# A four-layer graph network on one core: the one-hot masks of the edges' sources made by GpSimd between its gathers

## The diff under test

VectorE no longer makes `low_hot` with one operation over a batch's 8 visits (128x1024). GpSimd makes it with 8 operations of 128x128, one after each gather: those of batch n-2 between the gathers of batch n. `low_hot` and `low` have three buffers and not two; a new semaphore, `low_ready`, tells TensorE that a batch's masks are there. GpSimd waits for the batch's keys (`key_step`), and for the counts of the batch that had the buffer before (`near_ready`). To free memory in the attention stage, `visit_row`, `tile_base` and the loads and the scaling that fill them move from the stage that makes the node tables to the one that makes the edge tables.

```diff
@@ -434,9 +433,7 @@
             sp.wait_ge(none_ready, 1)
             sp.dma_start(group_b[:], k.visit_f[0, 1:1 + NV].partition_broadcast(P)).then_inc(v_loaded, 16)
             sp.dma_start(prev_b[:], k.visit_f[0, 0:NV].partition_broadcast(P)).then_inc(v_loaded, 16)
-            sp.dma_start(tile_f[:], k.visit_f[1, 1:1 + NV].partition_broadcast(P)).then_inc(v_loaded, 16)
             sp.dma_start(k.att_row[:], k.visit_i[0:2, :].rearrange("(a i) c -> a i c", a=1)).then_inc(v_loaded, 16)
-            sp.dma_start(k.visit_row[:], k.visit_i[2:4, :].rearrange("(a i) c -> a i c", a=1)).then_inc(v_loaded, 16)
             sp.dma_start(k.start_row[:], k.start_i.rearrange("(a p) c -> a p c", a=1)).then_inc(v_loaded, 16)
             sp.dma_start(k.slots[:, SLOTS - 1, :], none[:]).then_inc(v_loaded, 16)
             for t in range(NT):
...
@@ -719,10 +715,10 @@
         rec = sb("rec_s", [P, RING, B, MW])
         hs = sb("hs", [P, RING, B, TW])
         key = sb("key", [P, 2, B], F16)
-        low = sb("low_at", [P, 2, B])
+        low = sb("low_at", [P, 3, B])
         miss = sb("miss", [P, 2, P, B], F16)
         far = sb("far", [P, 2, B, P])
-        low_hot = sb("src_low_hot", [P, 2, B, P], F16)
+        low_hot = sb("src_low_hot", [P, 3, B, P], F16)
         pair_hot = sb("pair_hot", [P, 2, B, SW], F16)
         count = sb("count_s", [P, 2, B + 1, SW], F16)
         hit = sb("hit", [P, 2, B, P])
...
@@ -760,7 +756,7 @@
                                                         sem("acc_step"))
         near_ready, count_ready, count_written = (sem("near_ready"), sem("count_ready"),
                                                   [sem("count_written0"), sem("count_written1")])
-        deg_added = sem("deg_added")
+        deg_added, low_ready = sem("deg_added"), sem("low_ready")
         iota_ready, run_start, passed = sem("iota_ready"), sem("run_start"), sem("passed")
         acc_loaded, sums_zeroed, rec_written = sem("acc_loaded"), sem("sums_zeroed"), sem("records_written")
         iota_high = sb("iota_high", [P, NT])
...
@@ -815,19 +811,34 @@
 
         @block.gpsimd
         def _(pool):
+            def low_of(n, d, u):
+
+                m = nc.gpsimd.tensor_scalar(low_hot[:, (n.o + d) % 3, u, :], k.iota_low[:],
+                                            low[:, (n.o + d) % 3, u:u + 1], None, ALU.is_equal)
+                if u == B - 1:
+                    m.then_inc(low_ready, 1)
+
             def step(n):
-                if not n.has(0):
-                    return
                 s = n.o % RING
-                pool.wait_ge(rec_loaded[s], (n.round(0) + 1) * (16 * B))
-                if n.after(RING):
-
-                    pool.wait_ge(hw_ready, n(1, 1 - RING))
-                pool.sem_inc(passed, 1)
+                later = n.has(-2)
+                if later:
+                    pool.wait_ge(key_step, n(3, -4))
+                    pool.sem_inc(passed, 1)
+                if n.has(0):
+                    pool.wait_ge(rec_loaded[s], (n.round(0) + 1) * (16 * B))
+                    if n.after(RING):
+                        pool.wait_ge(hw_ready, n(1, 1 - RING))
+                    pool.sem_inc(passed, 1)
+                if later and n.after(5):
+                    pool.wait_ge(near_ready, n(B, -4 * B))
+                    pool.sem_inc(passed, 1)
                 for u in range(B):
-                    pool.indirect_dma_start(hs[:, s, u, :], None, k.table,
-                                            bass.IndirectOffsetOnAxis(rec[:, s, u, 0:1].bitcast(U32), 0)
-                                            ).then_inc(gathered[s], 16)
+                    if n.has(0):
+                        pool.indirect_dma_start(hs[:, s, u, :], None, k.table,
+                                                bass.IndirectOffsetOnAxis(rec[:, s, u, 0:1].bitcast(U32), 0)
+                                                ).then_inc(gathered[s], 16)
+                    if later:
+                        low_of(n, -2, u)
 
             nc.gpsimd.iota(iota_high[:], [[1, NT]], base=0, channel_multiplier=0,
                            allow_small_or_imprecise_dtypes=True).then_inc(iota_ready, 1)
...
@@ -963,13 +974,14 @@
                 if i:
 
                     pe.wait_ge(count_ready, n(B, d * B + i))
-                pe.matmul(near[:, s, 0:SW], low_hot[:, s, i, :], pair_hot[:, s, i, :], start=False,
+                pe.matmul(near[:, s, 0:SW], low_hot[:, (n.o + d) % 3, i, :], pair_hot[:, s, i, :], start=False,
                           stop=True, skip_group_check=(i > 0)).then_inc(near_ready, 1)
 
             def step(n):
                 if n.has(1):
                     carries(n, 1)
                     pe.wait_ge(hot_ready, n(1, 2))
+                    pe.wait_ge(low_ready, n(1, 2))
                     counts(n, 1, 0)
                 if n.has(-2):
                     gather_sums(n, -2, 0)
...
@@ -1076,7 +1088,7 @@
                         dve.wait_ge(near_ready, n(B, B))
                     v.scalar_tensor_tensor(key[:, m], k.group_v[:, bass.ds(n(B, 2 * B), B)], -float(P), rec[:, q, :, 1],
                                            ALU.mult, ALU.add).then_inc(key_step, 1)
-                    v.scalar_tensor_tensor(low[:, m], k.group_v[:, bass.ds(n(B, 2 * B), B)], -2.0 * P, rec[:, q, :, 4],
+                    v.scalar_tensor_tensor(low[:, (n.o + 2) % 3], k.group_v[:, bass.ds(n(B, 2 * B), B)], -2.0 * P, rec[:, q, :, 4],
                                            ALU.mult, ALU.add).then_inc(key_step, 1)
                 if here:
                     dve.wait_ge(fade_step, n(4, 2))
...
@@ -1097,9 +1109,6 @@
                 if next2:
                     v.tensor_tensor(pair_hot[:, m, :, AW:SW], rec[:, q, :, 6].unsqueeze(2).to_broadcast([P, B, NT]),
                                     iota_high[:].unsqueeze(1).to_broadcast([P, B, NT]), ALU.is_equal)
-                    dve.wait_ge(key_step, n(3, 8))
-                    v.tensor_tensor(low_hot[:, m], low[:, m].unsqueeze(2).to_broadcast([P, B, P]),
-                                    k.iota_low[:].unsqueeze(1).to_broadcast([P, B, P]), ALU.is_equal)
                 if here:
 
                     dve.wait_ge(count_ready, n(B, B))
...
@@ -1729,10 +1739,12 @@
             sp.dma_start(k.w1b[:], k.w1b_in).then_inc(loaded, 16)
             sp.dma_start(k.w2[:], k.w2_in).then_inc(loaded, 16)
             sp.dma_start(k.b1[:], k.b1_in).then_inc(loaded, 16)
+            sp.dma_start(tile_f[:], k.visit_f[1, 1:1 + NV].partition_broadcast(P)).then_inc(loaded, 16)
+            sp.dma_start(k.visit_row[:], k.visit_i[2:4, :].rearrange("(a i) c -> a i c", a=1)).then_inc(loaded, 16)
 
         @block.tensor
         def _(pe):
-            pe.wait_ge(loaded, 80)
+            pe.wait_ge(loaded, 112)
             for t in range(NT):
                 pe.matmul(y_ps[:, t // 4, (t % 4) * H:(t % 4 + 1) * H], k.x_t[:, t * P:(t + 1) * P], w1a[:],
                           start=True, stop=True).then_inc(y_ready, 1)
...
@@ -1752,7 +1764,8 @@
                 step(v.tensor_copy(k.y[:, t0:t1, 1], rest[:, q % 2, 0:w]))
                 step(v.tensor_tensor(k.y[:, t0:t1, 2], rest[:, q % 2, 0:w], k.y[:, t0:t1, 1], ALU.subtract))
 
-            dve.wait_ge(loaded, 80)
+            dve.wait_ge(loaded, 112)
+            step(v.tensor_scalar(k.tile_base[:], tile_f[:], float(P), None, ALU.mult))
             step(v.tensor_copy(b2_part[:, 0], b2[:]))
             step(v.tensor_tensor(b2_rest[:], b2[:], b2_part[:, 0], ALU.subtract))
             step(v.tensor_copy(b2_part[:, 1], b2_rest[:]))
```

More of the change, by code:

```diff
@@ L411, in node_tables @@
         visit_hot = sb("visit_hot", [100, 2, NV])
-        tile_f = sb("tile_f", [P, NV])
         hundred = sb("hundred", [P, 2])
@@ L503, in _ @@
                               s_ps[:, t % 2, 0:R].unsqueeze(2)).then_inc(s_copied, 1)
-            dve.wait_ge(v_loaded, 16 * 7)
+            dve.wait_ge(v_loaded, 16 * 5)
             step(v.tensor_copy(over_row[:], k.start_row[:, :, 2]))
@@ L516, in _ @@
             step(v.tensor_copy(k.group_v[:], group_b[:]))
-            step(v.tensor_scalar(k.tile_base[:], tile_f[:], float(P), None, ALU.mult))
             dve.wait_ge(by_visit_ready, 1)
@@ L1720, in edge_tables @@
         b2_sum = sb("b2_sum", [3, H])
+        tile_f = sb("tile_f", [P, NV])
         y_ps = c.enter_context(nc.psum_tensor("y_ps", [P, 7, CW], F32))
@@ L2242, in gnn_stack_kernel @@
         k.x_t = sb("x_t", [D, NP])
-        k.visit_row = sb("visit_row", [1, 2, NV], I32)
-        k.tile_base = sb("tile_base", [P, NV])
         with ExitStack() as c0:
@@ L2297, in gnn_stack_kernel @@
             k.ones_b = sb3("ones_b", [3, P], BF16)
+            k.visit_row = sb3("visit_row", [1, 2, NV], I32)
+            k.tile_base = sb3("tile_base", [P, NV])
             edge_tables(nc, k)
```

## The program it belongs to

```python
def _gat_relation(x, src, dst, mask, N, Wr, a_src, a_dst, br):
    h = x @ Wr
    s = h @ a_src
    d = h @ a_dst
    e = jax.nn.leaky_relu(s[src] + d[dst], negative_slope=NEG_SLOPE)
    e = jnp.where(mask, e, -jnp.inf)
    m = jax.ops.segment_max(e, dst, num_segments=N)
    w = jnp.where(mask, jnp.exp(e - m[dst]), 0.0)
    denom = jax.ops.segment_sum(w, dst, num_segments=N)
    alpha = w / denom[dst]
    msg = alpha[:, None] * h[src]
    return jax.ops.segment_sum(msg, dst, num_segments=N) + br
...
agg = jax.ops.segment_sum(msg, dst, num_segments=n)
```

## Baseline

| | before |
|---|---|
| median of 3 runs | 4204.68 us |
| the profiled execution's own time | 4201.25 us |
| its span | 4199.5 us |
| TensorE matmuls busy | 2915.3 us (69%) |
| VectorE busy | 2575.9 us (61%) |
| GpSimd busy | 2419.3 us (58%) |
| ScalarE busy | 1462.9 us (35%) |

### One profiled run, no edit

The page is one execution under the profiler, slowest core; times in us unless marked ns, Lnnn a source line. Parts: engine busy times, 40 slices in busy tenths (PEclk is TensorE's granted clock), DMA queues, the critical chain, the costliest instruction groups (busy, mean ns, idle before and its releaser), DMA issues. The chain is left out here.

```text
span 4199.5 us, 76379 instructions
## 1 busy us (share of the span) xinstructions
PE 2915.3 (69%) x16134; PEld 1999.8 (48%) x16135; DVE 2575.9 (61%) x9305; ACT 1462.9 (35%) x3181; POOL 2419.3 (58%) x1836
## 2 busy tenths in 40 slices
PE   1637777777777776564678766877787777777852
PEld 1325555555555554331333325666666666666641
DVE  7149999999999998658654345444444444444422
ACT  0125555555545554330100002433333333334320
POOL 0067777777777776400000003888888888888880
PEclk9956565556556555567887777999988999999876
DMA  1364343434434347836133212555555555555543
GB/s 43 103 132 114 110 116 103 124 103 111 115 108 119 103 111 86 88 106 167 37 98 74 63 36 32 55 54 53 54 53 54 53 54 53 54 53 53 54 43 76
DMA packets 654307, 338.20 MB, mean 81 GB/s; under 512 B 437168, under 2 KB 614627, under 8 KB 653284
## 3 DMA queue, kind: packets, MB, share of 16 engines
q0 software_dynamic: 148736, 86.57, 22.1%
q1 hardware_dynamic: 487814, 143.62, 16.1%
q10 hardware_dynamic: 17568, 106.20, 6.3%
HBM read 158.05 MB, written 202.84 MB: 86 GB/s over the span
## 5 line engine op out<-in xcount | busy, mean ns | idle before, releaser
L1847 POOL DMA_INDIRECT sums<-el_rows,el_idx x816 | 1269.1, 1555 | 781.2 <-DVE el_rows L2061 532.8
L828 POOL DMA_INDIRECT at_hs<-table,at_rec_s x976 | 1142.5, 1171 | 429.1 <-issue 298.9
L966 PE MATMUL near_ps<-at_pair_hot,at_src_low_hot 128*128 128x425 f16 x976 | 484.4, 496 | 358.7 <-ACT at_count_s L864 256.6
L864 ACT CAST at_count_s<-near_ps 128x400 f16<-128x400 f32 x976 | 482.6, 494 | 633.3 <-PE near_ps L966 563.6
L2059 DVE CAST el_idx<-el_place 128x4 uint32<-128x4 f32 x204 | 35.3, 173 | 841.5 <-DMA sums<-el_rows,el_idx 819.1
L938 PEld LDWEIGHTS sums_ps<-at_hw,at_hit 128*128 128x128 f32 x1952 | 460.5, 331 | 18.8 <-issue 13.6
L938 PE MATMUL sums_ps<-at_hw,at_hit 128*128 128x66 f32 x1952 | 444.4, 409 | 9.1 <-DVE acc L1012 9.1
L966 PEld LDWEIGHTS near_ps<-at_pair_hot,at_src_low_hot 128*128 128x128 f16 x976 | 134.2, 138 | 527.2 <-ACT at_count_s L864 338.2
L1409 PE MATMUL sum_total<-chunk,sum_parts 128*128 128x512 f16 (+1 forms) x700 | 260.0, 385 | 119.2 <-DVE chunk L1511 97.7
L1004 DVE TENSOR_SCALAR at_pair_hot<-iota_wide,at_rec_s 128x400 f16<-128x400 f16 x976 | 319.7, 330 | 0.0
L1995 ACT ACTIVATE el_h<-el_h_ps,el_valid 128x128 f32<-128x128 f32 x816 | 232.6, 368 | 249.9 <-PE el_h_ps L1909 243.3
(11 more groups left out here) (339 smaller groups left out, 5013.9 us busy)
## 6 DMA issues: line engine op xcount, KB each, us to landing
slots<-at_count_s ACTq DMA_DIRECT2D x122, 850.0 KB
chunk<-slots SPq DMA_DIRECT2D x480, 100.0 KB
el_rec<-attr SPq DMA_DIRECT2D x816, 32.0 KB
attr<-in_edge_attr SPq DMA_DIRECT2D x19, 1248.0 KB
at_rec_s<-meta SPq DMA_DIRECT2D x992, 3.5 KB
at_hs<-table,at_rec_s POOLq DMA_INDIRECT x976
el_pair<-meta SPq DMA_DIRECT2D x816, 1.0 KB
sums<-el_rows,el_idx POOLq DMA_INDIRECT x816
```

The lines of the kernel that those rows point to most:

```text
L828: pool.indirect_dma_start(hs[:, s, u, :], None, k.table, bass.IndirectOffsetOnAxis(rec[:, s, u, 0:1].bitcast(U32), 0)).then_inc(gathered[s ...
L864: a.copy(count[:, (n.o + d) % 2, i, 0:AW], near[:, (n.o + d) % 2, 0:AW]).then_inc(count_ready, 1)
L966: pe.matmul(near[:, s, 0:SW], low_hot[:, s, i, :], pair_hot[:, s, i, :], start=False, stop=True, skip_group_check=(i > 0)).then_inc(near_r ...
L1847: pool.indirect_dma_start(k.sums_flat[a], bass.IndirectOffsetOnAxis(idx[:, j, a:a + 1], 0), rows[:, j, a, :], None, compute_op=ALU.add).th ...
```

## On the chip

The edit cost 12.7% of the run time.

The changed kernel takes 4736.32 us (median of 8 runs, 4731.5 to 4746.43) and the kernel before, on the same chip, 4204.1 us: a ratio of 1.1266, 95% interval 1.1254 to 1.1279. It is 12.7% slower, by 532 us.

What follows compares the result with a forecast made beforehand. GpSimd was taken to bound the attention stage: 11.9 + 2.2 less 0.25 gives 13.9 us a batch against 12.4, 122 x 1.5 = 183 us more; two thirds, about 125 us, gave 4330 us, range 4135 to 4430.

Steps and rivals of the forecast that it cites:

- the engine which takes the masks has little room: Attention stage: GpSimd's own pace is 11.9 us per batch, 0.5 us under the stage's 12.4 us.
- The direction, slower: Whole kernel: slower was given chance 0.58, faster 0.35, within 0.2% 0.07.
- the price of a mask: GpSimd in the attention stage: 0.28 us for each of eight 128x128 masks, 2.2 us per batch.
- The discount of a third for hiding in the gaps: GpSimd's gaps between gathers: masks may partly hide there, so two thirds of 183 us, about 125 us, was taken.
- The other side that was named: GpSimd's 0.30 us gaps hold the masks wholly; stage gains 0.5 us per batch, 61 us, for 4144 us; faster 0.35.
- the gather held up by VectorE's batched mask would give something back: GpSimd's gathers: the one lengthened by the batched mask, 1.19 us against 0.94, may give back 0.25 us per batch.
- VectorE's own pace would fall by the 1.22 us it gave up: VectorE in the attention stage: losing the batched mask takes its own pace down to about 11 us per batch.
- The shorter lead: TensorE waits for masks made two batches later, leaving less lead over VectorE's stops of about 4 us; no size given.
- The moved loads and the moved scaling: Loads and a 128x1024 scaling moved between stages: worth a few us at most.

## Afterwards

### Why the prediction was wrong

**That the engine which takes the masks has little room was right.** The trace before showed GpSimd at 11.9 of 12.4 us a batch from 1100 to 1400 us, with 0.5 us of slack (1.1 us on average over the stage, 130.2 us of waits in 122 batches), and the 1.22 us that VectorE gave up could bring at most that slack. The direction, slower, followed from it. After the change GpSimd is nearly full, with 0.65 us of waits a batch, and VectorE idles: from 1100 to 1400 us it waits 70.0 us for TensorE's sums.

**The main cause of the 532 us is GpSimd's time for the masks: 8 x 0.72 = 5.8 us a batch on an engine that had 0.5 to 1.1 us free.** With the masks put back on VectorE and everything else of the change kept, the kernel took 4199.2 us against 4195.8 (ratio 1.0016). With all eight masks made ahead of the gathers it took 4661 us, and gathers, masks and gaps filled 1199.9 of 1200 us on GpSimd.

**The step that failed is the price of a mask.** It was put at 0.28 us, from a 128x128 selection of 0.292 us, the nearest GpSimd operation in the trace. Alone, from 5 to 20 us, where no other engine worked, the mask took 0.597 us while the selection took 0.287 and a copy 0.288; in the loop it took 0.716 to 0.725 us on average. Size and type were alike; the kind of instruction made the factor of two. With 0.72 for 0.28 the prediction's line gives 11.9 + 5.8 - 0.25 = 17.4 us a batch where it had 13.9; 17.1 were measured (16.5 of GpSimd's own work and 0.65 of waits). That it comes so near is partly luck, as the next three steps show.

**The discount of a third for hiding in the gaps was wrong: nothing hid.** It would have made 407 us of 122 x 5.0 = 610, short of the 532 measured. The gap ahead of a gather fell from 0.30 to 0.17 us, but the usual gather grew from 0.94 to 1.03 us. From one gather to the next, where nothing was held up, it was 1.25 us before and 1.86 after: 0.61 us more, the whole price of a mask alone. The other side that was named, masks that fit wholly into the gaps, would have needed a mask of less than 0.30 us that also hides; neither held.

**That the gather held up by VectorE's batched mask would give something back came out in size by two moves against each other.** A gather fell from 1.188 to 1.139 us on average between 1100 and 1400 us, 0.4 us a batch, where 0.25 had been put down. But the usual one grew by 0.08 us, so the time in which gathers are held up fell by more. And the masks are held up themselves: one of 1.24 us, against a least time of 0.59, began together with VectorE's 0.69 us product of two tiles in SBUF. The Trainium skill, "SBUF — State Buffer", section "Who interferes with whom", says that a VectorE instruction with two SBUF inputs contends with a GpSimd instruction that reads SBUF. This trace agrees for that mask, and for a gather of 2.50 us (1.03 as a rule), whose row numbers come from a tile in SBUF and which ended 0.85 us after VectorE's two-input operation of 1.96 us. Of the 0.12 us between 0.72 and 0.60, 0.09 go with VectorE's work: the masks from 600 to 1800 us that ran beside none of its four operations that write `at_far`, `at_hw`, `at_miss` and `pair_hot` took 0.63 us.

**That VectorE's own pace would fall by the 1.22 us it gave up was wrong as well, without harm here.** Its busy time in the whole kernel went from 2575.9 to 2562.6 us, 13 us, where 122 x 1.217 = 148 had been taken away. Its other instructions grew: the one that makes `pair_hot`, 8 times a batch, from 0.330 to 0.393 us, and the growth is where it ran beside a GpSimd mask (0.413 us, against 0.316 beside a gather alone). VectorE was no longer full, so the forecast did not miss by this; what it costs through VectorE's part in the round told below was not measured.

**The shorter lead was named and given no price.** GpSimd's new waits alone cost next to nothing (the 1.0016 above). Together with masks made between the gathers they close a round: keys from VectorE, a turn of GpSimd with its gathers, TensorE's counts, the next keys. Making the masks ahead of the gathers took the time from 532 to 465 us above the kernel before, so the order is some 67 us of the loss. It is not small in itself: with copies in the masks' place, 0.29 us each alone, the kernel still took 4513 us, with 2.6 us of waits a batch, and 4344 us with the copies moved ahead of the gathers. That the order acts through this round is read from the waits that went; it was not shown by a run of its own. So the right price alone would not have made the sum right for a cheaper mask; with the true mask GpSimd was so full that the round showed as only 0.65 us a batch.

**The moved loads and the moved scaling** were put at a few us; they are inside the 3.4 us between 4199.2 us, the kernel with the masks put back on VectorE, and 4195.8.

### What to carry to other kernels

Before work goes to an engine, add up that engine's own pace per batch, gaps included, and not its busy share: GpSimd's 58% over the whole kernel was 96% (11.9 of 12.4 us) in a stretch of the stage that mattered, and 92% over the stage (130 us of waits in 1564). Take the price of an operation from the same kind of instruction, not from one of the same size; if the trace has none, a range with a factor of two is honest. And where an engine both fetches ahead and feeds the next step, its fetches should stand behind what the others wait for: the order alone was worth some 67 us with slow masks and 174 us with quick ones, each time against the kernel before on the same chip.

### What the runs showed of the hardware that was not expected

- GpSimd's operation of a tile with a column costs by itself 0.299, 0.430 and 0.597 us at 8, 64 and 128 columns, 2.6 ns for each column from 64 to 128; at 128 columns it costs the same in float32 (0.602). A selection took 0.192 us at 8 columns and 0.287 at 128, 0.8 ns a column. The Trainium skill, "GPSIMD Engine Reference", section "4.1 Engine selection", has one-input elementwise work roughly at line rate on GpSimd; with the clock of 1.2 GHz that its section "1. Specifications" gives, one column in each cycle would be an estimate of 0.83 ns. The selection agrees with that. The operation with a column does not, and there the measurement decides: it takes three times as long for each column.
- A mask between two gathers shortens the gap ahead of a gather from 0.30 to 0.17 us, but the usual gather grows from 0.94 to 1.03 us with it (0.98 with copies between); with the masks all ahead of the gathers they are 0.95 and 0.30 us again.
- Halving a mask's columns took 0.17 us from it alone, 0.16 us from the masks in the loop that nothing held up, and 0.06 us from the average: those that ran beside VectorE's 1.96 us operation became longer (0.96 to 1.51 us).
- The hold-up goes both ways: a mask on GpSimd beside VectorE's larger operations took 0.78 us against 0.63, and VectorE's 128x400 mask operation beside it 0.413 us against 0.316.
